# Attention B: the row maxima run 1.44 iterations ahead instead of two

## The chip, the cores and the metric

One core of a Trainium2 chip runs the whole program. The time is device microseconds from start to end of one execution. The kernel is one launch that chains eight blocks of a small hybrid network; the change touches one stage of one of them, the softmax stage of attention B.

## What is computed

The reference applies eight residual blocks, each on the layer norm of x: attention A, feed-forward, attention B, feed-forward, a linear recurrence, a mixture of experts, a delta-rule attention, a mixture of experts. x is 4 x 1024 x 128. Attention B, cut to what matters:

```python
latent = x @ Wc_down
q = (latent @ Wq_up).reshape(Bsz, Tlen, N_HEAD, HEAD_DIM)      # 16 heads of 8
kv = latent @ Wkv_up
k, v = (kv[..., :HEAD_DIM], kv[..., HEAD_DIM:])                # one k and v for all heads
att = jnp.einsum('bthd,bsd->bhts', q, k) * scale
att = jnp.where(causal[None, None], att, -jnp.inf)
att = jax.nn.softmax(att, axis=-1)
y = jnp.einsum('bhts,bsd->bthd', att, v).reshape(Bsz, Tlen, C)
return y @ Wc_proj
```

The softmax needs the maximum of each row of the 1024 x 1024 causal score matrix ahead of the exponentials.

## The kernel before

attend_shared (L1080 on) does the softmax and the sum over values. Its work is 16 iterations (`ITS`): 4 batches by 4 groups of 4 heads, with Q, K and the row maxima of each. An iteration has two independent jobs, and both engines' orders are written out by hand.

**The maxima.** They are made ahead of the scores. `make_rows` (L1194) writes one row block of scores (queries on the partitions) into one of three PSUM banks `rows`; VectorE's `maxima` (L1330) reduces it into `top`, which frees the bank. An iteration has `NUNIT` = 36 row blocks. Blocks 0 to 7 are near ones (the diagonal, for four heads; five matmuls, L1199 and L1201); blocks 8 to 35 are far ones (L1208): of these 8 to 23 are a single matmul of 512 columns and 24 to 35 are two matmuls of 384+128 or 256+256. After block 35 VectorE reduces `top` to `M` (L1348). TensorE turns M (`turn`, L1213) into the bank of block 2, VectorE negates it (`neg`, L1353) and splits it into three bf16 parts (`split`, L1350). Row 2 of the next set may use the bank only after the negation (`turned_is_read`, L1218). SP writes the parts to memory (L1130) and, once they have landed, reads them back as three extra rows of Q (L1133); so a score matmul subtracts the maximum by itself.

**The scores.** `make_scores` (L1176) makes one of nine blocks per iteration in two halves; ScalarE takes the exponential (L1301); `sum_values` (L1221) multiplies by V. TensorE's `iteration` (L1243) has nine steps p = 0 to 8. Step p makes the two halves of score block p+1 (in step 8 block 0 of the next iteration, after `loads`, L1240, has waited for its Q), then sums block p. Between these pieces lie four slots a step, 36 in all, each filled by `some_rows` with one row block: after each half of the scores, and two more in or after the sums (for steps 5 to 8, whose sum is one piece, both after it).

**The distance.** Iteration `it` makes row blocks 0 to 35 of set it+2, and turns M of set it+1 in step 0, behind row 1. Ahead of the loop rows(0) and rows(1) are made whole, 72 blocks, with turn(0) between. Iterations 14 and 15 make no rows. VectorE's `iteration` (L1363) has maxima 0 and 1 of it+2, then split(it+1), then maxima 2 to 35. SP's `iteration` (L1135) waits for all rows of it+1, loads Qm and Km of it+3 (`load_rows`, 18 DMAs), waits for the scores of it-1, loads Q and K of it+1 (18 DMAs), waits for the split, then writes and reads the maxima (`send_and_load`, L1126).

Of the kernel before, what the change touches and what calls it, by code (L numbers as in the profile page):

```python
# [407 lines left out]
ITS = B * HG  # L408
# [649 lines left out]
NUNIT = TB + 4 * len(FAR_ROWS)  # L1058
UNITS = range(NUNIT)
# [9 lines left out]
NB = len(BLOCKS)  # L1069
# [3 lines left out]
             [(2, 1), (4, 0), (4, 1)], [(5, 0)], [(6, 0)], [(7, 0)], [(8, 0)]]  # L1073
LAST_SUM = [max(p for p in range(NB) for q, _ in SUM_ORDER[p] if q == i) for i in range(NB)]
LOW_SUMS = 3
SUM_LAG = 1


def attend_shared(nc, name, V, OT, C, scale, load, nload, mx):


    with Stage(nc, name) as st:
# [14 lines left out]
        NR = 3  # L1097
# [23 lines left out]
        @block.sync  # L1121
        def _(sp):
            def load_rows(it, u):
                load(sp, Qm, Km, it, u, s_loadm[u])

            def send_and_load(it, u):  # L1126

                load(sp, Q, K, it, u, s_load[u])
                sp.wait_ge(s_split, it * NSTEP + NSTEP)
                sp.dma_start(mx[:, bass.ds(it, 1), :, :].squeeze(1).rearrange("i j (k q) -> (j k) i q", q=P),  # L1130
                             parts[:, :, :]).then_inc(s_mx, 16)
                sp.wait_ge(s_mx, it * 16 + 16)
                sp.dma_start(Q[QC:QC + PARTS, u, :, :], mx[:, bass.ds(it, 1), :, :].squeeze(1)).then_inc(s_load[u], 16)  # L1133

            def iteration(r, u, rows_too=True):  # L1135
                it = r * 2 + u
                if rows_too:
                    sp.wait_ge(s_rows, it * NUNIT + 2 * NUNIT)
                    load_rows(it + 3, 1 - u)
                sp.wait_ge(s_scores, it * (2 * NB) + SC0)  # L1140
                send_and_load(it + 1, 1 - u)

            load_rows(0, 0)
            load_rows(1, 1)
            sp.wait_ge(s_rows, NUNIT)
            load_rows(2, 0)
            sp.wait_ge(s_ones, 1)
            send_and_load(0, 0)
            with sp.Fori(0, LAST - 1) as r:
                iteration(r, 0)  # L1150
                iteration(r, 1)
            iteration(LAST - 1, 0)
            iteration(LAST - 1, 1, rows_too=False)
            iteration(LAST, 0, rows_too=False)
# [17 lines left out]
        def _(pe):  # L1172
# [45 lines left out]
            def turned_is_read(it):  # L1218
                pe.wait_ge(s_split, it * NSTEP + 1)
# [20 lines left out]
            def loads(r, u):  # L1240
                pe.wait_ge(s_load[u], (nload + 1) * 16 * (r + 1))

            def iteration(r, u, final=False, rows_too=True):  # L1243
                it = r * 2 + u
                units = iter(range(NUNIT if rows_too else 0))

                def some_rows(n):
                    for _ in range(n):
                        c = next(units, None)
                        if c == 0:  # L1250
                            pe.wait_ge(s_loadm[u], nload * 16 * (r + 2))
                        if c == NR - 1:
                            turned_is_read(it + 1)
                        if c is not None:
                            make_rows(it + 2, u, c)

                for p in range(NB):
                    i = p + SUM_LAG
                    ahead = (it, u, i) if i < NB else (it + 1, 1 - u, i - NB)
                    scored = i < NB or not final  # L1260
                    if i == NB and scored:
                        loads(r + u, 1 - u)
                    if scored:
                        make_scores(*ahead, 0)
                    some_rows(1)
                    if scored:
                        make_scores(*ahead, 1)
                    some_rows(1)
                    if p == 0 and not final:
                        turn(it + 1)  # L1270
                    sum_values(it, u, p, some_rows)
                    some_rows(2 if len(SUM_ORDER[p]) == 1 else 1)
                some_rows(NUNIT)

            pe.sem_inc(s_scores, SC0)
            pe.sem_inc(s_sum, SU0)
            for it in range(2):
                pe.wait_ge(s_loadm[it], nload * 16)
                if it:
                    turn(0)  # L1280
                    turned_is_read(0)
                for c in range(NUNIT):
                    make_rows(it, it, c)
            loads(0, 0)
            for i in range(SUM_LAG):
                for h in range(2):
# [1 line left out]
            with pe.Fori(0, LAST) as r:  # L1288
                iteration(r, 0)
                iteration(r, 1)  # L1290
            iteration(LAST, 0, rows_too=False)
            iteration(LAST, 1, final=True, rows_too=False)

        @block.scalar
        def _(act):
# [33 lines left out]
        def _(dve):  # L1329
# [32 lines left out]

            def iteration(r, u):  # L1363
                it = r * 2 + u
                maxima(it + 2, UNITS[0:NR - 1])
                dve.wait_ge(s_mx, it * 16 + 16)
                split(it + 1)
                maxima(it + 2, UNITS[NR - 1:])

            dve.sem_inc(s_read, NR)  # L1370
            maxima(0, UNITS)
            split(0)
            maxima(1, UNITS)
            with dve.Fori(0, LAST) as r:
                iteration(r, 0)
                iteration(r, 1)
            dve.wait_ge(s_mx, 16 * (ITS - 1))
            split(ITS - 1)

# [1206 lines left out]
```

## Time and profile before

| | us |
|---|---|
| runs of the kernel before | 2183.29 median of 3 (2182.9 to 2191.57) |
| the profiled execution | 2182.73, span 2180.9 |
| TensorE busy | 1885.7 (86%) |
| VectorE busy | 1439.9 (66%) |
| ScalarE busy | 1039.3 (48%) |
| exponentials of attention B (L1301) | 282.4, 288 of 1022 ns |
| maxima of single rows blocks (L1343) | 298.3, 640 of 526 ns |
| maxima of near blocks (L1336) | 85.9, 128 of 690 ns |

The busy time of TensorE includes modelled ends of pipelined matmuls, so the start of one matmul to the start of the next is the better measure of cost. A time in brackets behind an instruction is the idle time of its engine just before it and what ended it. The granted clock of TensorE is given as a share of 2.4 GHz: 1.00 or 0.50.

### The profile page before, as it was taken

What the parts mean: (1) busy time and instruction counts of PE and PEld (TensorE: products, weight loads), DVE (VectorE), ACT (ScalarE), POOL (GpSimd) and SP (SyncE); (2) the same over time, 40 slices, a digit from 0 to 9 for tenths busy, and PEclk for the clock granted to TensorE, in tenths of its full rate; (3) what the DMA queues carried; (4) which work ended last, traced back from release to release, by engine and by line L of the source; (5) the groups of instructions that cost most, each with busy time, mean ns of one, the idle gap of its engine ahead of it and who ended that gap; (6) DMA issues with size and microseconds to landing.
All of it is one profiled execution on the core that took longest, in us unless ns stands there. A gap on an engine that the chain in (4) does not pass through costs nothing. (4 is left out here: it accounts for less than half of the span.)

```text
span 2180.9 us, 42557 instructions
## 1 busy us (share of the span) xinstructions
PE 1885.7 (86%) x15254; PEld 1162.9 (53%) x15254; DVE 1439.9 (66%) x3231; ACT 1039.3 (48%) x1441; POOL 507.7 (23%) x458
## 2 busy tenths in 40 slices
PE   5489998988859999999998786799996899679998
PEld 3244434455523444444444554577663899567776
DVE  5267777764438888888872446688784664657787
ACT  2178888844331656565566435233334332423333
POOL 0100000000230000000000020366864425126666
PEclk9789999998875999999999898899997999879999
DMA  4400000000042133223310001000000000000000
GB/s 108 99 19 14 22 16 20 15 3 1 2 100 52 37 53 52 45 44 55 55 30 2 1 2 40 1 1 1 1 1 11 1 1 1 1 1 11 11 11 11
DMA packets 47801, 51.89 MB, mean 24 GB/s; under 512 B 12284, under 2 KB 30860, under 8 KB 47636
## 3 DMA queue, kind: packets, MB, share of 16 engines
q1 hardware_dynamic: 45872, 50.19, 11.7%
q8 instruction: 68, 1.11, 0.2%
q14 instruction: 49, 0.40, 0.1%
q10 hardware_dynamic: 1812, 0.18, 0.1%
HBM read 37.63 MB, written 12.71 MB: 23 GB/s over the span
## 5 line engine op out<-in xcount | busy, mean ns | idle before, releaser
L1862 POOL TENSOR_TENSOR X<-X,moe_part 128x512 f32<-128x512 f32 x256 | 324.8, 1269 | 208.7 <-DVE moe_part L1817 207.1
L1301 ACT ACTIVATE attn2s_Pr<-attn2s_scores 128x1024 f32<-128x1024 f32 x288 | 282.4, 1022 | 177.7 <-PE attn2s_scores L1189 120.1
L1343 DVE TENSOR_REDUCE attn2s_top<-attn2s_rows 128x1 f32<-128x512 f32 (+3 forms) x640 | 298.3, 526 | 54.4 <-PE attn2s_rows L1208 52.9
L1730 PEld LDWEIGHTS moe_y<-experts_w2T,moe_glu 128*128 128x128 f32 x2048 | 268.0, 192 | 121.5 <-issue 119.0
L733 ACT ACTIVATE attn0s_Pr<-attn0s_scores 128x1024 f32<-128x1024 f32 x288 | 279.2, 1022 | 65.6 <-PE attn0s_scores L667 65.5
L1787 ACT ACTIVATE moe_glu<-moe_limited 128x512 f32<-128x512 f32 x256 | 160.7, 629 | 265.7 <-DVE moe_limited L1808 265.7
L1721 PE MATMUL moe_h<-XnT,experts_w1T 128*128 128x512 f32 x512 | 266.9, 604 | 22.8 <-PEq L54 22.8
L1730 PE MATMUL moe_y<-experts_w2T,moe_glu 128*128 128x128 f32 x2048 | 269.3, 275 | 0.5 <-ACT moe_glu L1787 0.5
L1808 DVE TENSOR_SCALAR moe_limited<-moe_h,experts_b 128x512 f32<-128x512 f32 x256 | 192.1, 750 | 70.9 <-PE moe_h L1721 69.9
L667 PE MATMUL attn0s_scores<-attn0s_Q,attn0s_K 32*128 32x128 f32 (+3 forms) x2304 | 169.3, 409 | 58.3 <-ACT attn0s_Pr L733 24.1
L751 DVE TENSOR_SCALAR attn0s_Pr<-attn0s_Pr 128x1024 f32<-128x1024 f32 x224 | 155.5, 694 | 67.0 <-ACT attn0s_Pr L733 64.5
L1817 DVE TENSOR_TENSOR moe_part<-moe_y,routes 128x512 f32<-128x512 f32 x256 | 176.9, 691 | 34.2 <-PE moe_y L1730 1.7
L1208 PE MATMUL attn2s_rows<-attn2s_Km,attn2s_Qm 72*128 72x512 bf16 (+3 forms) x640 | 169.8, 334 | 3.8 <-DVE attn2s_top L1343 2.1
L667 PEld LDWEIGHTS attn0s_scores<-attn0s_Q,attn0s_K 32*128 32x128 f32 x2304 | 88.8, 190 | 150.1 <-ACT attn0s_Pr L733 116.4
L1236 PE MATMUL attn2s_summed<-attn2s_Pr,attn2s_Vs 128*32 128x128 f32 (+3 forms) x2304 | 166.2, 389 | 0.7 <-ACT attn2s_Pr L1301 0.7
L695 PE MATMUL attn0s_summed<-attn0s_Pr,attn0s_Vs 128*32 128x128 f32 (+3 forms) x2304 | 155.0, 388 | 1.0 <-DVE attn0s_Pr L751 1.0
L1189 PE MATMUL attn2s_scores<-attn2s_Q,attn2s_K 75*128 75x512 bf16 (+3 forms) x640 | 133.9, 317 | 1.6 <-ACT attn2s_Pr L1301 0.8
L1208 PEld LDWEIGHTS attn2s_rows<-attn2s_Km,attn2s_Qm 72*128 72x128 bf16 x640 | 53.8, 98 | 127.1 <-DVE attn2s_top L1343 83.6
L1169 POOL COPY attn2s_Vs<-attn_V 128x64 f32 x16 | 3.7, 236 | 497.6 <-PE attn2s_summed L1236 497.2
L1336 DVE TENSOR_REDUCE attn2s_top<-attn2s_rows 128x4 f32<-128x512 f32 x128 | 85.9, 690 | 45.8 <-PE attn2s_rows L1201 44.6
L749 DVE SCALAR_TENSOR_TENSOR attn0s_Pr<-attn0s_Pr,c_cap 128x1024 f32<-128x1024 f32 x64 | 75.5, 1222 | 39.4 <-ACT attn0s_Pr L733 39.4
L695 PEld LDWEIGHTS attn0s_summed<-attn0s_Pr,attn0s_Vs 128*32 128x32 f32 x2304 | 56.1, 110 | 76.9 <-DVE attn0s_Pr L751 42.9
(358 smaller groups left out, 2649.0 us busy)
## 6 DMA issues: line engine op xcount, KB each, us to landing
attn2s_Qm<-attn_qc SPq DMA_DIRECT2D x144, 64.0 KB
attn2s_Q<-attn_qc SPq DMA_DIRECT2D x144, 64.0 KB
attn0s_K<-attn_k SPq DMA_DIRECT2D x64, 48.0 KB
attn0s_Q<-attn_q SPq DMA_DIRECT2D x64, 48.0 KB
attn_qc<-attn2p_parts SPq DMA_DIRECT2D x8, 384.0 KB
attn2s_Km<-attn_kc SPq DMA_DIRECT2D x144, 16.0 KB
attn2s_K<-attn_kc SPq DMA_DIRECT2D x144, 16.0 KB
X<-in_L_attn_a_x_dram SPq DMA_DIRECT2D x8, 256.0 KB, 5.4
```

What stands on the lines that cost most here:

```text
L667: mm = pe.matmul(scores[:, half(n, j // 2), j % 2, at:at + w], K[rows, u, kb * P:(kb + 1) * P], Q[rows, u, q0:q0 + w], start=True, stop=True)
L695: mm = pe.matmul(summed[32 * j:32 * j + 32, q0 // GW, q0 % GW:q0 % GW + w], Vs[:, u, kb, j, :], Pr[:, n % NPR, j, at:at + w], start=(i in ...
L733: act.activation(Pr[:, n % NPR, 2 * h:2 * h + 2, :], scores[:, half(n, h), :, :], ACT.Exp, scale=scale).then_inc(s_exp, 1)
L1208: mm = pe.matmul(rows[:, c % NR, at:end], Qm[:, u, j, qb * P:(qb + 1) * P], Km[:, u, 0, kb * P:(kb + n) * P], start=True, stop=True)
L1236: mm = pe.matmul(summed[32 * j:32 * j + 32, q0 % GW:q0 % GW + w], Vs[:, u, kb, :], pr, start=(n == 0 and p in (0, LOW_SUMS)), stop=True, s ...
L1301: act.activation(Pr[:, (NB * u + i) % NPR, 2 * h:2 * h + 2, :], scores[:, h, :, :], ACT.Exp, scale=scale).then_inc(s_exp, 1)
L1343: ins = dve.reduce_max(top[:, j, qb, kb // 4 + 1:kb // 4 + 2], rows[:, c % NR, at:end], AX_X)
L1721: pe.matmul(h[:, n % 2, :], EX.w1T[:, e, :], XnT[:, g * GW:(g + 1) * GW], start=True, stop=True).then_inc(s_h, 1)
L1730: mm = pe.matmul(y[:, n % RING, i, :], glu[:, n % RING, i * P:(i + 1) * P], EX.w2T[:, e, :], start=True, stop=True)
L1808: dve.tensor_scalar(limited[:, n % RING, :], h[:, n % 2, :], EX.b1[:, n % E:n % E + 1], LIMIT, ALU.add, ALU.min).then_inc(s_lim, 1)
L1817: dve.tensor_tensor(part[:, n % RING, :, :], y[:, n % RING, :, :], r, ALU.mult).then_inc(s_part, 1)
L1862: pool.tensor_tensor(xt, xt, part[:, n % RING, :, :], ALU.add).then_inc(s_sum, 1)
```

## The change

`EARLY_ROWS` = 16 splits each set of 36 row blocks. Iteration `it` now makes blocks 16 to 35 of set it+1 in slots 0 to 19, then blocks 0 and 1 of set it+2, turns M of it+1 (the turn takes a slot of its own, now in step 5), then blocks 2 to 15 of set it+2. Ahead of the loop rows(0) is made whole and rows(1) up to block 15, with turn(0) behind row 1 of set 1. Iteration 14 makes blocks 16 to 35 of set 15. VectorE follows in the same order. SP does send_and_load(it+1) ahead of load_rows(it+3), in the loop and ahead of it.

```diff
+EARLY_ROWS = 16
...
             def iteration(r, u, rows_too=True):
                 it = r * 2 + u
+                sp.wait_ge(s_scores, it * (2 * NB) + SC0)
+                send_and_load(it + 1, 1 - u)
                 if rows_too:
                     sp.wait_ge(s_rows, it * NUNIT + 2 * NUNIT)
                     load_rows(it + 3, 1 - u)
-                sp.wait_ge(s_scores, it * (2 * NB) + SC0)
-                send_and_load(it + 1, 1 - u)
...
             load_rows(0, 0)
             load_rows(1, 1)
+            sp.wait_ge(s_ones, 1)
+            send_and_load(0, 0)
             sp.wait_ge(s_rows, NUNIT)
             load_rows(2, 0)
-            sp.wait_ge(s_ones, 1)
-            send_and_load(0, 0)
...
-            def iteration(r, u, final=False, rows_too=True):
+            def iteration(r, u, final=False, early_too=True):
                 it = r * 2 + u
-                units = iter(range(NUNIT if rows_too else 0))
+                late = [] if final else list(range(EARLY_ROWS, NUNIT))
+                early = list(range(EARLY_ROWS)) if early_too else []
+                turned = [final]
 
                 def some_rows(n):
                     for _ in range(n):
-                        c = next(units, None)
-                        if c == 0:
-                            pe.wait_ge(s_loadm[u], nload * 16 * (r + 2))
-                        if c == NR - 1:
-                            turned_is_read(it + 1)
-                        if c is not None:
+                        if late:
+                            make_rows(it + 1, 1 - u, late.pop(0))
+                        elif not turned[0] and (not early or early[0] == NR - 1):
+                            turn(it + 1)
+                            turned[0] = True
+                        elif early:
+                            c = early.pop(0)
+                            if c == 0:
+                                pe.wait_ge(s_loadm[u], nload * 16 * (r + 2))
+                            if c == NR - 1:
+                                turned_is_read(it + 1)
                             make_rows(it + 2, u, c)
...
-                    if p == 0 and not final:
-                        turn(it + 1)
...
-            for it in range(2):
-                pe.wait_ge(s_loadm[it], nload * 16)
-                if it:
-                    turn(0)
-                    turned_is_read(0)
-                for c in range(NUNIT):
-                    make_rows(it, it, c)
+            pe.wait_ge(s_loadm[0], nload * 16)
+            for c in range(NUNIT):
+                make_rows(0, 0, c)
+            pe.wait_ge(s_loadm[1], nload * 16)
+            for c in range(NR - 1):
+                make_rows(1, 1, c)
+            turn(0)
+            turned_is_read(0)
+            for c in range(NR - 1, EARLY_ROWS):
+                make_rows(1, 1, c)
...
             def iteration(r, u):
                 it = r * 2 + u
+                maxima(it + 1, UNITS[EARLY_ROWS:])
                 maxima(it + 2, UNITS[0:NR - 1])
                 dve.wait_ge(s_mx, it * 16 + 16)
                 split(it + 1)
-                maxima(it + 2, UNITS[NR - 1:])
+                maxima(it + 2, UNITS[NR - 1:EARLY_ROWS])
 
             dve.sem_inc(s_read, NR)
             maxima(0, UNITS)
+            maxima(1, UNITS[0:NR - 1])
             split(0)
-            maxima(1, UNITS)
+            maxima(1, UNITS[NR - 1:EARLY_ROWS])
             with dve.Fori(0, LAST) as r:
                 iteration(r, 0)
                 iteration(r, 1)
+            maxima(ITS - 1, UNITS[EARLY_ROWS:])
```

## Rows read from the trace of the kernel before

**Rows 1.** Busy time by stretch: opening, one loop period, iteration 14 (no rows).

```profile
core 0: us, PE busy (x) PEld busy (x) DVE busy (x) ACT busy (x) POOL busy (x), PEclk, DMA share, GB/s
643.20:668.10 24.90, 20.75 (x80) 6.89 (x81) 23.03 (x49) 0.00 (x0) 0.00 (x0) 0.64 0.15 26
...
762.20:793.50 31.30, 30.21 (x283) 13.80 (x281) 25.59 (x56) 18.59 (x21) 0.24 (x1) 1.00 0.30 48
...
1137.70:1157.40 19.70, 19.30 (x193) 7.34 (x193) 1.48 (x6) 16.57 (x19) 0.00 (x0) 1.00 0.09 14
```

**Rows 2.** Timeline, weight loads of far row blocks: start, duration, engine, line, operation.

```profile
655.00 0.10 PEld L1208 LDWEIGHTS attn2s_rows<-attn2s_Km,attn2s_Qm 72*128 72x128 bf16 x1 [0.50 <-DVE attn2s_top L1343]
655.60 0.11 PEld L1208 LDWEIGHTS attn2s_rows<-attn2s_Km,attn2s_Qm 72*128 72x128 bf16 x1 [0.49 <-DVE attn2s_top L1343]
...
661.11 0.13 PEld L1208 LDWEIGHTS attn2s_rows<-attn2s_Km,attn2s_Qm 72*128 72x128 bf16 x2 [0.53 <-DVE attn2s_top L1343]
661.77 0.13 PEld L1208 LDWEIGHTS attn2s_rows<-attn2s_Km,attn2s_Qm 72*128 72x128 bf16 x2 [0.53 <-DVE attn2s_top L1343]
```

**Rows 3.** Timeline of VectorE: maxima of the 28 far blocks of set 1.

```profile
676.20 17.60 DVE L1343 TENSOR_REDUCE attn2s_top<-attn2s_rows 128x1 f32<-128x512 f32 x40
```

**Rows 4.** Timeline of TensorE: the first masked score of iteration 0.

```profile
692.27 0.63 PE L1181 MATMUL attn2s_scores<-attn2s_Q,attn2s_K 75*128 75x512 bf16 x1
```

**Rows 5.** Waits of TensorE, 702 to 1137 us: total, times, longest.

```profile
PE attn2s_rows L1199 <- DVE attn2s_neg L1353: 12.0, 13, 1.1
```

**Rows 6.** Timeline of TensorE: a turn in the loop and row 2 behind it.

```profile
762.38 0.27 PE L1216 MATMUL attn2s_rows<-c_ident,attn2s_M 128*32 128x128 f32 x1
...
764.31 0.39 PE L1199 MATMUL attn2s_rows<-attn2s_Km,attn2s_Qm 72*128 72x128 bf16 x4 [1.08 <-DVE attn2s_neg L1353]
```

**Rows 7.** Timeline of VectorE: negation and last cast of the last split.

```profile
1138.12 0.28 DVE L1353 TENSOR_SCALAR attn2s_neg<-attn2s_rows 32x128 f32<-32x128 f32 x1 [0.45 <-PE attn2s_rows L1216]
...
1139.56 0.21 DVE L1357 CAST attn2s_parts<-attn2s_rest 32x128 bf16<-32x128 f32 x1
```

**Rows 8.** Timeline of TensorE in iteration 0: starts of step 2 and step 5.

```profile
707.28 0.38 PE L1181 MATMUL attn2s_scores<-attn2s_Q,attn2s_K 75*128 75x512 bf16 x1
...
717.19 0.60 PE L1189 MATMUL attn2s_scores<-attn2s_Q,attn2s_K 75*128 75x512 bf16 x2
```

**Rows 9.** Timeline of TensorE in iteration 14: steps 0, 2, 5, 8, and the turn.

```profile
1135.99 1.04 PE L1189 MATMUL attn2s_scores<-attn2s_Q,attn2s_K 75*128 75x384 bf16 x8
1137.73 0.28 PE L1216 MATMUL attn2s_rows<-c_ident,attn2s_M 128*32 128x128 f32 x1 [0.70 <-DVE attn2s_M L1348]
...
1140.94 0.39 PE L1181 MATMUL attn2s_scores<-attn2s_Q,attn2s_K 75*128 75x512 bf16 x1
...
1148.37 1.04 PE L1189 MATMUL attn2s_scores<-attn2s_Q,attn2s_K 75*128 75x512 bf16 x4
...
1154.57 0.39 PE L1181 MATMUL attn2s_scores<-attn2s_Q,attn2s_K 75*128 75x512 bf16 x1
```

**Rows 10.** SP's queue: first of 36 loads; maxima written, read once landed; the same later.

```profile
1011.22 0.28 SPq L1394 DMA_DIRECT2D attn2s_Qm<-attn_qc  x1
...
1026.12 0.34 SPq L1130 DMA_DIRECT2D attn_mx<-attn2s_parts  x1
1033.35 0.27 SPq L1133 DMA_DIRECT2D attn2s_Q<-attn_mx  x1
...
1109.52 0.34 SPq L1130 DMA_DIRECT2D attn_mx<-attn2s_parts  x1
1111.03 0.25 SPq L1133 DMA_DIRECT2D attn2s_Q<-attn_mx  x1
```

**Rows 11.** Timeline of TensorE: a near row block, and the scores behind it.

```profile
703.72 0.39 PE L1199 MATMUL attn2s_rows<-attn2s_Km,attn2s_Qm 72*128 72x128 bf16 x4
...
704.16 0.60 PE L1189 MATMUL attn2s_scores<-attn2s_Q,attn2s_K 75*128 75x256 bf16 x4
```

**Rows 12.** Busy time by stretch in step 0 of iteration 0 (columns as above).

```profile
701.00:702.00 1.00, 1.00 (x17) 0.46 (x7) 0.86 (x5) 0.00 (x0) 0.00 (x0) 0.50 0.55 76
```

More of the change, by code:

```diff
@@ L1273, in iteration @@
                 some_rows(NUNIT)
+                assert turned[0] and not late and not early
             pe.sem_inc(s_scores, SC0)
             pe.sem_inc(s_sum, SU0)
-            for it in range(2):
-                pe.wait_ge(s_loadm[it], nload * 16)
-                if it:
-                    turn(0)
-                    turned_is_read(0)
-                for c in range(NUNIT):
-                    make_rows(it, it, c)
+            pe.wait_ge(s_loadm[0], nload * 16)
[8 more added lines that the diff above has]
+                make_rows(1, 1, c)
             loads(0, 0)
@@ L1290, in _ @@
                 iteration(r, 1)
-            iteration(LAST, 0, rows_too=False)
-            iteration(LAST, 1, final=True, rows_too=False)
+            iteration(LAST, 0, early_too=False)
+            iteration(LAST, 1, final=True, early_too=False)
         @block.scalar
```

## The prediction

> **What bounds the kernel now.** I read the spans first, then busy time by stretch, then the order of instructions in the stretches where the change acts. Attention B's softmax stage (attend_shared) runs from about 632 to 1178 us of the span and has three regimes. In its opening, before any score is made, VectorE is the bound: it is busy 23.0 of 24.9 us at the row maxima, with TensorE at half clock and short of free banks [rows 1]. In the loop TensorE is the bound: 30.2 of 31.3 us busy at full clock, VectorE 25.6, ScalarE 18.6 [rows 1]. In the two last iterations no rows are made: 19.3 of 19.7 us of TensorE, ScalarE 16.6 (which there takes turns with it), VectorE 1.5 [rows 1]. So the opening has work of VectorE that nothing covers, and the end has VectorE idle. One loop period is 31.3 us.
>
> **Part 1, the opening: twenty far rows leave it.** Before, rows(0) and rows(1) are both made whole, 72 row blocks, before the first score. After, rows(1) stops at block 16. Blocks 16 to 35 are 8 blocks of 512 columns and 12 made of two pieces (384+128 or 256+256). TensorE can issue one only as VectorE frees a bank, so the distance from weight load to weight load is VectorE's price: 0.60 us for a 512 block, 0.66 us for a two-piece one [rows 2]. Check: 16 x 0.597 + 12 x 0.663 = 17.5 us, and the 40 reductions of one set's far blocks take 17.60 us [rows 3]. What leaves is 8 x 0.597 + 12 x 0.663 = 12.7 us. The first score now starts at 692.27 [rows 4]; it should start near 679. The bounds here are narrow, 12 to 13.5.
> The turn of M(0) also moves from ahead of row 0 of set 1 to behind row 1. Two row blocks then fill the latency of M, turn and negation, in which TensorE stood before. Two blocks cost VectorE about 1.3 us and the turn's round trip is some 0.8, so 0.5 us is gained (between 0 and 0.8). Sum of the opening: -13.2 us.
> Can the first score be later for another reason? It needs Q and K of iteration 0 and the maxima from memory. SP issues those loads earlier than before (send_and_load(0) ahead of load_rows(2)), and the chain of the maxima starts at about 670: start of the negation to the end of the last cast 1.65 us [rows 7], a write that took 1.5 us with an empty queue [rows 10] and a read of the same 24 KB, which no row times and I take at 1.5 to 2.1, so it ends near 675, ahead of 679. Nothing is charged. load_rows(2), pushed behind that chain, is issued at about 673 to 680 and wanted at some 695: covered by 14 us.
>
> **Part 2, the loop: the stall at the turn.** Before, TensorE waits for the negation each time: 12.0 us in 13 waits, mean 0.92 [rows 5]; by issue times the hole is a little larger, 1.0 us (the turn at 762.38, sixteen small matmuls of 0.6 us, the next row at 764.31 [rows 6]). The reason is that VectorE is still at the maxima of rows 0 and 1 when the turn is done. After, the turn stands behind row 1 and a whole sum_values of step 5 (1.0 us), so VectorE is free when it ends. But in step 5 both remaining slots come one after the other, turn and then row 2, whose wait is for that negation: nothing is between them. The clean turn shows the price: turn at 1137.73 [rows 9], negation at 1138.12 for 0.28 us [rows 7], about 0.12 us more to reach TensorE, so 0.77 us from turn to row, less the turn's own 0.2: a hole of 0.57 us. The gain is 1.0 - 0.57 = 0.43 us in 13 iterations; iteration 0, which had no such wait, gains 0.57 us of it. 13 x 0.43 - 0.57 = 5.0 us. Bounds: 0 (VectorE late at the new place too) and 1.0 x 13 = 13 us (no hole at all).
> Instructions are the same in number, so the rest of TensorE's load stays: a far row costs it 0.21 us (three steps with twelve far rows take 717.19 - 707.28 = 9.91 us [rows 8], without rows 1148.37 - 1140.94 = 7.43 us [rows 9]), a near row 0.44 us (703.72 to 704.16 [rows 11]). VectorE has 0.60 to 0.66 x 4 = 2.4 to 2.65 us per step against TensorE's 2.8 or more, so far rows first and near rows in steps 5 to 7 find free banks; the three rows that end an iteration wait for maxima of rows three earlier, done by then. Cost nothing; if VectorE lagged by a block there, it would be up to 0.3 us an iteration.
>
> **Part 3, the transfer of the maxima moves near to its use.** This is the step that could turn the sign. Before, split(it+1) is at the start of iteration it and SP is busy issuing 36 loads from 1011.22 on; the write of the maxima then queues behind them and takes 7.2 us (1026.12 to 1033.35) [rows 10], and nobody cares, since the scores need it some 10 us later. After, the split is in step 5, and step 8 needs the result. Count from the turn: 0.39 to the negation, 1.65 for the split [rows 7], 1.5 us for a write with nothing ahead (1109.52 to 1111.03) [rows 10], and 2.1 for the read at the upper end: 5.7 us; with 0.7 more for a write with stragglers ahead, 6.4. TensorE meanwhile: hole and row 2 = 0.77 + 0.44; step 6 = 2.0 + 4 x 0.44 = 3.8; step 7 = 2.0 + 0.44 + 3 x 0.21 = 3.1 (2.07 us for a step without rows is 1154.57 - 1148.37 over three [rows 9]); 8.1 us. Slack 1.7 to 2.4 us. Is the queue empty then? SP issues the 36 loads of the next buffers from 0.39 + 1.65 + 1.5 = 3.6 us after a turn; in the row such a set and the write behind it had passed 22.1 us after the first load (1011.22 to 1033.35 [rows 10]); so the queue is empty at most 26 us after a turn, and the next write comes at 30.8 + 2.0 = 33. I charge nothing in the loop.
> The order of SP's two halves is swapped: load_rows(it+3) now waits behind the maxima's chain, its 18 DMAs go out in step 7 and after, and its rows are wanted 22 us later. Also nothing.
> The Trainium skill, "DMA: Bandwidth & Descriptors", section "Rules for kernel authors", speaks against the change: issue a DMA early, compute, and wait for it late. Taken by itself it would have the maxima written at the start of an iteration, as now; no row here shows the stall that it would foresee.
>
> **Part 4, iteration 14 gets twenty rows.** From step 0 to step 5 it takes 12.38 us without rows [rows 9], 0.70 of it a hole before the turn, 0.2 the turn. After: 12.38 - 0.9 + 20 x 0.21 = 15.6. In step 5 the turn comes right after row 35 and one group of scores, so it waits for the last maximum: a hole of 0.70 as now [rows 9], up to 0.9, plus 0.2 for the turn. From the turn to step 8 there are only 5.7 us of work, against a chain of 5.7 to 6.4: 0 to 0.7 us. Sum: +3.2 + 1.1 + 0.1 = +4.4 us (bounds 3.5 and 5.5). Iteration 15 is unchanged.
>
> **Sum.** -13.2 - 5.0 + 4.4 = -13.8 us. The profiled execution's time is 2182.73 us (span 2180.9), 0.56 under the median of the runs; its own forecast is 2168.9, and that of the median is 2183.29 - 13.8 = 2169.5 us, -0.63%.
>
> **The rivals.**
> A. The loop gains nothing: the new place costs as much as the old one, because the row that waits is directly behind the turn. For it: the hole of 0.57 us is certain, and any lag of VectorE at that point adds to it. Against: VectorE has a whole sum_values to catch up. -13.2 + 4.4 = -8.8: 2174.5 us, within 0.5%.
> B. The clock. The first scores run at half clock: a masked score matmul takes 0.63 us [rows 4] against 0.38 [rows 8], and the granted clock is still 0.50 at 701 to 702 us [rows 12]. Ahead of them stand the far rows, in which TensorE issues one block in each 0.6 us and fell from 1.00 to 0.50. If, with eight instead of 28 such blocks ahead, the scores begin at the high clock, some 9 us of half-speed work shrink to about 5.5: another -3.5 us, 2166.0 us. Against: the opening's mean clock is 0.64 although TensorE is busy 20.75 of 24.9 us in it [rows 1], so sparse rows do not hold it up. The Trainium skill, "TensorE: Matmul & The Clock Gate", section "HAM oscillation — how this bites in real kernels", has the clock fall in idle stretches between bursts and each burst begin slow again; by it the first scores gain only where the sparse stretch ahead of them is short enough.
> C. Slower: the maxima's write is not alone in the queue. If loads of the next buffers are still under way at the turn, the write takes up to 7.2 us as in the loop of before [rows 10], say 6.2, and the chain 0.39 + 1.65 + 6.2 + 2.1 = 10.3 us, against 8.1 of cover: a stall of 2.2 us in each of 14 iterations, +31, so 2183.3 - 13.8 + 31 = about 2200 us. It decides from a write of 4.0 us (where the stall begins) and turns the sign from 5.0 us. For it: the writes of the loop took 5 us and more. Against: the 7 us between the end of the loads and the write.
> D. The order isn't as read, the stage's length stays: 2183. The pieces (late blocks on both engines, turn ahead of row 2, splits) agree in the diff, so this is small.
>
> **How the numbers follow.** Forecast with all steps 0.57, A 0.20, B 0.13, C 0.06, D 0.04. A difference under 0.5% (10.9 us) is about what a measurement of this kernel can't tell from none. The forecast's -13.8 has some chance (a sixth of its own) to land above -10.9, by the bounds of parts 2 and 4; so faster 0.48 + 0.13 + a little of A = 0.64, same 0.20 + 0.09 and D = 0.30, slower 0.06. Range: down to B with more of the loop's hole gone, -20, 2163; up to A with part 4 at its upper bound and an opening of 12, -6, 2177.5.
>
> **What would show it.** Right: the first masked score near 679 us; VectorE busy in the second last iteration; turns 30.8 us apart; a wait for the negation of about 0.5 us, 14 times; writes of the maxima of 1.5 to 2.2 us; no wait of TensorE for Q from mx. Wrong: turns 31.3 apart (A); granted clock of 1.00 at the first scores (B); a wait of TensorE at step 8 for the load of Q (C); twenty far rows still ahead of the first score (D).

## The result, and the profile after

The changed kernel takes 2178.53 us (median of 20 runs, 2166.47 to 2185.55) against 2184.30 of the kernel before (20 runs, 2179.68 to 2191.57): a ratio of 0.9972, 95% interval 0.9962 to 0.9983, so about 6 us gained where 13.8 were forecast, and just above the stated range. The profiled execution took 2180.28 us (span 2178.5). It enters the stage 0.9 us later than that of before, leaves it 5.0 us earlier, and loses 2.7 us in the output projection behind it (45.2 us from its first matmul to the start of the last group with its weights, against 42.5; the other profiles of this study have 41.7 to 44.5, and the change doesn't touch that stage). The stage itself, from the first row matmul to the first of the projection, fell from 535.3 to 529.4 us: -5.9 us, near the -5.8 between the medians of the runs.

By stretch of the stage. A masked score is a score matmul with a mask matmul behind it, and the mark is the start of the first mask matmul, 0.43 us after that of the score matmul (692.70 us before, 680.38 after); step 8 begins with the masked scores of the next iteration:

| stretch | before | after | difference | forecast |
|---|---|---|---|---|
| first row to first masked score | 49.5 | 36.2 | -13.2 | -13.2 |
| first masked score to step 8 of iteration 0 | 33.2 | 38.3 | +5.0 | +0.6 |
| thirteen periods, iterations 1 to 13 | 406.5 | 403.8 | -2.8 | -5.6 |
| step 8 of iteration 13 to step 8 of 14 | 22.3 | 27.35 | +5.0 | +4.4 |
| the rest | 23.8 | 23.8 | 0 | 0 |

The busy time by stretch: the opening's first set, one period, and iteration 14. It answers to [rows 1].

```profile
core 0: us, PE busy (x) PEld busy (x) DVE busy (x) ACT busy (x) POOL busy (x), PEclk, DMA share, GB/s
644.10:669.10 25.00, 22.44 (x91) 8.06 (x91) 23.19 (x50) 0.00 (x0) 0.00 (x0) 0.64 0.26 52
772.50:803.50 31.00, 30.48 (x285) 13.93 (x281) 25.62 (x55) 18.72 (x20) 0.24 (x1) 1.00 0.33 49
1126.10:1149.50 23.40, 22.57 (x218) 9.42 (x216) 16.97 (x42) 15.96 (x18) 0.00 (x0) 1.00 0.13 18
```

VectorE has moved its work: 17.0 us of it now lie in iteration 14, where it had 1.5. The timeline of TensorE in the changed kernel, answering to [rows 4], [rows 6] and [rows 9]: the first score, a turn with row 2 behind it, step 8 of iteration 0, the turn of iteration 14 and its step 8.

```profile
679.95 0.63 PE L1182 MATMUL attn2s_scores<-attn2s_Q,attn2s_K 75*128 75x512 bf16 x1
...
710.37 0.28 PE L1217 MATMUL attn2s_rows<-c_ident,attn2s_M 128*32 128x128 f32 x1
711.17 0.39 PE L1200 MATMUL attn2s_rows<-attn2s_Km,attn2s_Qm 72*128 72x128 bf16 x4 [0.52 <-DVE attn2s_neg L1363]
...
718.42 0.38 PE L1182 MATMUL attn2s_scores<-attn2s_Q,attn2s_K 75*128 75x512 bf16 x1
...
1143.66 0.28 PE L1217 MATMUL attn2s_rows<-c_ident,attn2s_M 128*32 128x128 f32 x1 [0.70 <-DVE attn2s_M L1358]
...
1149.54 0.39 PE L1182 MATMUL attn2s_scores<-attn2s_Q,attn2s_K 75*128 75x512 bf16 x1
```

The waits of TensorE from 702 to 1137 us, answering to [rows 5]: 0.52 us each, where 0.92 stood.

```profile
PE attn2s_rows L1200 <- DVE attn2s_neg L1363: 7.3, 14, 0.5
```

The queue of SP in iteration 0, answering to [rows 10]: the write of the maxima lands in 1.5 us, 3.7 us after the turn the read is out, and no wait stands at step 8.

```profile
712.58 0.36 SPq L1131 DMA_DIRECT2D attn_mx<-attn2s_parts  x1
714.09 0.26 SPq L1134 DMA_DIRECT2D attn2s_Q<-attn_mx  x1
```

What stands out is the clock. Busy time by stretch from the first scores on, changed kernel:

```profile
680.00:688.00 8.00, 7.25 (x35) 2.81 (x33) 2.67 (x5) 5.27 (x5) 0.00 (x0) 0.50 0.55 85
688.00:696.00 8.00, 8.00 (x51) 2.98 (x48) 3.58 (x6) 2.05 (x2) 0.00 (x0) 0.50 0.23 37
696.00:700.00 4.00, 4.00 (x16) 1.60 (x18) 1.35 (x4) 1.31 (x2) 0.00 (x0) 0.55 0.00 0
700.00:704.00 4.00, 4.00 (x61) 2.32 (x56) 3.86 (x12) 3.18 (x4) 0.00 (x0) 1.00 0.00 0
```

TensorE is at 1.2 GHz (0.50) until 699.6 us, 19.2 us after the first masked score at 680.38, although from 688 us on it has work all the time. In the kernel before it reached 2.4 GHz at 702.1 us, 9.4 us after the first masked score at 692.70. The low clock ends at nearly the same time; the scores had started 12 us earlier.

It also begins at nearly the same time. Around the near rows of set 1 the clock is at 1.00 for a moment, and it falls again at 678.2 us before and 679.1 us after. The kernel before, from that fall to the first score and from there to the rise:

```profile
678.20:692.20 14.00, 13.51 (x35) 2.68 (x36) 14.00 (x33) 0.00 (x0) 0.00 (x0) 0.50 0.19 35
692.20:702.00 9.80, 9.05 (x50) 4.32 (x48) 4.14 (x14) 5.27 (x5) 0.00 (x0) 0.50 0.44 71
```

So the low phase is not longer in the changed kernel (20.5 us against 23.9). Before, 14 us of it lay under the far rows of the opening, where VectorE is busy all the time (14.00 of 14.00) and sets the pace. The change took most of these rows out, and 19.2 us of the low phase now lie behind the first masked score instead of 9.4: 9.9 us more at half speed, which is 4.9 us of lost time, where the table has +5.0.

### The profile page after: what moved, and what is told of

Its sections match the earlier page's. It is cut to its first block and busy times, and to the rows that moved or that the text cites. A ratio compares the mean times of both kernels' runs of the same rounds, so it can differ in the third digit from the quotient of the medians.

```text
span 2178.5 us, 42557 instructions
## 1 busy us (share of the span) xinstructions
PE 1889.5 (87%) x15254; PEld 1165.4 (53%) x15254; DVE 1439.9 (66%) x3231; ACT 1039.9 (48%) x1441; POOL 507.8 (23%) x458
## 5 line engine op out<-in xcount | busy, mean ns | idle before, releaser
L695 PEld LDWEIGHTS attn0s_summed<-attn0s_Pr,attn0s_Vs 128*32 128x32 f32 x2304 | 56.1, 110 | 76.6 <-DVE attn0s_Pr L751 42.9
```

The lines of the kernel that those rows point to most:

```text
L695: mm = pe.matmul(summed[32 * j:32 * j + 32, q0 // GW, q0 % GW:q0 % GW + w], Vs[:, u, kb, j, :], Pr[:, n % NPR, j, at:at + w], start=(i in ...
```

## The experiments

Two theories of the +5.0 us of iteration 0 were set against each other. *Clock and rows:* the near rows that stood in steps 0 and 1 are now far ones, and with far rows there the clock rises later. *Order:* the stretch is long by its own order of work. A third, *chance*, is that the clock's rise has no tie to what TensorE does. A fourth, that it depends on how long ago the clock fell, has no run of its own; the table of all profiles bears on it. The other runs test the loop's hole and the transfer's cover.

**Fillers in the opening.**

```diff
             for c in range(NR - 1, EARLY_ROWS):
                 make_rows(1, 1, c)
+                if c >= TB:
+                    filler(c)
...
+            def filler(n):
+                pe.matmul(scores[:, n % 2, n // 2 % 2, :], C["ident_b"][:, :], four(C["neg_qk_b"]), start=True,
+                          stop=True, skip_group_check=True)
```

> The changed kernel, with one extra 512-column matmul of the mask into an idle score bank behind each of the eight far rows of set 1 ahead of the loop (its result is overwritten). The changed kernel has 38.5 us from the first masked score to step 8 of iteration 0 (before: 33.5; a loop period 31.1). Theory clock: iteration 0 is long because it runs at half clock until 699.8 us; the fillers hold TensorE at the high level into the first scores, so the stretch falls to 31 to 34 us and the kernel gains 4 to 7 us on the changed one (ratio to before near 0.994). Rival order: the stretch is long by its own order of work (loads, ScalarE's table, far rows ahead of near ones) or because the extra iteration work is there in any case; then it stays at 38 us and the opening is up to 1 us longer.

Measured: 0.9980 of before (0.9959 to 1.0001), no clear difference from the changed kernel, nor from the kernel before. The fillers did hold the clock at 1.00 into the first scores, but it fell at 685.5 us, in step 0, and came back at 699.2; from the first masked score to step 8 it took 37.05 us, 1.2 less than the changed kernel. So the high clock at the start is not enough: it has to outlive step 0. This alone favours neither side.

**The same order of blocks, near ones last ahead of the loop.**

```diff
+OPENING = list(range(TB, EARLY_ROWS)) + list(range(TB))
...
-            for c in range(NR - 1, EARLY_ROWS):
-                make_rows(1, 1, c)
+            for c in range(NR - 1, EARLY_ROWS):
+                make_rows(1, 1, c, OPENING)
```

> The changed kernel with the sixteen blocks of set 1 ahead of the loop in another order: far blocks 8 to 15 first, near blocks 0 to 7 last, right ahead of the first score. No work is added. Theory clock, and that near rows (five matmuls each, back to back) are what the clock rises on, while far rows one per 0.6 us let it fall: the first score comes up to 1.6 us later (near rows at half clock cost 0.85 us each against VectorE's 0.65), and the clock is high from the first scores on or soon after; first score to step 8 falls from 38.5 to 31 to 34 us, net gain 3 to 6 us on the changed kernel. Rival order: 38 us still. Rival chance (the clock's rise falls at random in iteration 0): the stretch differs from run to run, with no tie to the order.

Measured: 0.9959 of before (0.9938 to 0.9980), runs from 2165.63 to 2182.07. In the profile the clock rose at 675.2 us and stayed:

```profile
671.00:675.00 4.00, 4.00 (x26) 2.75 (x25) 3.36 (x6) 0.00 (x0) 0.00 (x0) 0.50 0.54 76
675.00:679.00 4.00, 2.98 (x19) 1.40 (x17) 2.09 (x4) 1.80 (x2) 0.00 (x0) 0.97 0.53 67
679.00:685.00 6.00, 5.35 (x62) 2.73 (x62) 3.94 (x6) 4.68 (x6) 0.00 (x0) 1.00 0.55 70
685.00:691.00 6.00, 6.00 (x60) 3.04 (x60) 4.71 (x13) 4.07 (x6) 0.00 (x0) 1.00 0.55 69
```

First masked score to step 8 took 30.81 us instead of 38.26, with the same instructions in that stretch, and the stage 522.05 instead of 529.4. The theory *order* is out: with the clock high, the order of the changed kernel costs nothing. That the +5.0 us is time at the low clock is shown by this. But the spread of the runs, and the next profile of the same kernel, show that the clock is not sure to stay high, and the interval overlaps that of the changed kernel.

> Near blocks last ahead of the loop, once more. Two profiles with this order differ: in one the clock stayed high through iteration 0 (30.8 us to step 8), in the other (with the gap) it fell 5 us after the first masked score and stayed low for 27 us (42.9 us). Theory: the near rows bring the clock up ahead of the scores, but steps 0 and 1 with far rows can lose it again, by where the chip's own timing falls: either 31 or 38 to 43 us, nothing between. Rival: 31 us always for this kernel without the gap.

This time (2182.76 us, one run) the clock rose ahead of the scores, fell at 685.0 and came back at 712.3: 43.3 us to step 8. The stretches at the low clock have TensorE busy throughout:

```profile
681.00:685.00 4.00, 2.33 (x28) 1.14 (x27) 1.19 (x2) 3.99 (x5) 0.00 (x0) 1.00 0.53 75
685.00:697.00 12.00, 12.00 (x66) 4.43 (x63) 5.10 (x9) 3.83 (x5) 0.00 (x0) 0.50 0.34 47
697.00:711.00 14.00, 14.00 (x98) 5.94 (x98) 7.46 (x20) 5.35 (x6) 0.00 (x0) 0.50 0.01 1
```

**The changed kernel once more.**

> The changed kernel once more, to see how its clock's rise in iteration 0 varies. Theory: far rows first leave TensorE at half clock for 19 us or more after the first score in this profile too, first masked score to step 8 38 us or more. Rival chance: about 10 us and 33 us this time.

2183.02 us. The clock stayed low until 712.6 us, 35.1 us after the first masked score; 45.5 us to step 8, the stage 536.8 us, 1.5 longer than that of before.

```profile
680.00:712.00 32.00, 31.25 (x184) 12.52 (x183) 14.31 (x32) 13.13 (x14) 0.00 (x0) 0.50 0.16 25
```

So the loss in iteration 0 is 5 us in one profile and 12 in another, which is a good part of the runs' spread of 19 us.

**Near rows back in steps 0 and 1.** The test of the rows: far blocks 8 to 23 of set 1 ahead of the loop, near blocks 0 to 7 and then 24 to 35 in iteration 0.

```diff
+OPENING = list(range(TB, TB + EARLY_ROWS)) + list(range(TB)) + list(range(TB + EARLY_ROWS, NUNIT))
...
-            with pe.Fori(0, LAST) as r:
+            iteration(0, 0, order=OPENING)
+            iteration(0, 1)
+            with pe.Fori(1, LAST) as r:
```

> The changed kernel with set 1 taken in another order: far blocks 8 to 23 ahead of the loop, near blocks 0 to 7 and then 24 to 35 in iteration 0 (TensorE's and VectorE's first two iterations are written out ahead of the loop for it). So steps 0 and 1 of iteration 0 have near rows again, as in the kernel before; the number of blocks ahead of the loop is still 16 and no work is added. The opening loses eight near rows at half clock for eight far ones: first masked score 34.5 to 35.5 us after the first row (changed kernel 36.2). Iteration 0 has sixteen near rows instead of eight, +1.8 us of TensorE at the high clock. Theory clock and rows: the clock rises some 10 us after the first score as in the kernel before, so first masked score to step 8 is 33.2 + 1.8 = 35 us or less. Rival (the clock's rise depends on when the scores start, or on chance, not on which rows stand there): rise 19 us or more after the first score, 40 us.

Measured: 0.9947 of before (0.9926 to 0.9967), four runs within 7.4 us; the interval just touches that of the changed kernel (0.9962 to 0.9983). In the profile the clock rose at 680.3 us, 3.1 us after the first masked score (677.19), and did not fall in the stage's loop:

```profile
676.00:680.00 4.00, 4.00 (x10) 1.20 (x9) 2.09 (x4) 1.24 (x1) 0.00 (x0) 0.50 0.56 85
680.00:684.00 4.00, 3.25 (x40) 1.84 (x39) 1.39 (x2) 3.81 (x5) 0.00 (x0) 0.96 0.55 86
684.00:688.00 4.00, 4.00 (x52) 2.42 (x51) 2.78 (x4) 1.94 (x2) 0.00 (x0) 1.00 0.54 87
```

32.98 us to step 8 although eight more near rows are in it; stage 522.7 us. The number is what *clock and rows* expected, but the order of events is not. The timeline of TensorE around the rise:

```profile
679.75 0.63 PE L1185 MATMUL attn2s_scores<-c_neg_kq_b,c_ident_b 128*128 128x512 bf16 x1
681.13 0.61 PE L1191 MATMUL attn2s_scores<-attn2s_Q,attn2s_K 75*128 75x384 bf16 x4 [0.75 <-ACT attn2s_Pr L1315]
681.58 0.39 PE L1202 MATMUL attn2s_rows<-attn2s_Km,attn2s_Qm 72*128 72x128 bf16 x4
```

The first near row of iteration 0 starts at 681.58, 1.3 us after the rise, so near rows in steps 0 and 1 did not bring it. What TensorE had done was far rows and the first eight score and mask matmuls, and the changed kernel has the same eight at half clock (679.95 to 683.4), and its rise comes 16 us after them. The edit also took the near rows of set 1 out of the opening, and with them the moment at 1.00 there: the clock had been low since 653.0 us, 24.2 us ahead of the first masked score, not 1.2 as in the changed kernel. At most the near rows kept the clock up once it was up.

**The kernel before with near rows last ahead of the loop.**

> The kernel before with the 36 blocks of set 1 ahead of the loop in another order: far blocks first, near blocks 0 to 7 last. Theory clock: the kernel before also starts its scores at half clock (until 701.9 us), and loses what the changed one loses, only less: first masked score to step 8 falls from 33.2 to about 31, the opening is up to 1.6 us longer or equal, net -1 to -2.5 us on before, ratio 0.999. Rival: it loses nothing there, since its near rows come in steps 0 and 1: 33 us again.

Measured: 0.9984 of before (0.9973 to 0.9995). The clock rose at 692.3 us, 1.0 us ahead of the first masked score, and the stretch took 30.52 us instead of 33.24. The kernel before loses 2.7 us in the same place; the change made this loss larger.

All profiles of the study but that of the old order of SP, in one table; "fall" is how long ahead of the first masked score the low phase that ends with that rise began, and "rise" the time from the first masked score to the last rise of the clock in iteration 0 or ahead of it.

| kernel | rows in steps 0 and 1 | fall, us | rise, us | to step 8, us |
|---|---|---|---|---|
| before | near | 14.5 | 9.4 | 33.2 |
| before, near last in the opening | near | 38.5 | 1.0 ahead | 30.5 |
| near in steps 0 and 1 | near | 24.2 | 3.1 | 33.0 |
| the same, gap and table | near | 26.2 | 7.9 | 33.8 |
| near last in the opening | far | 24.9 | 1.1 ahead | 30.8 |
| changed | far | 1.2 | 19.2 | 38.3 |
| changed, again | far | 2.4 | 35.1 | 45.5 |
| gap behind the turn | far | 1.5 | 18.9 | 37.7 |
| 28 early | far, near from step 2 | 8.4 | 18.9 | 38.0 |
| fillers | far | 5.5 behind | 19.2 | 37.0 |
| 12 early | far | 4.8 behind | 32.1 | 44.3 |
| near last, again | far | 5.6 behind | 32.9 | 43.3 |
| near last and gap | far | 5.6 behind | 32.9 | 42.9 |

Two things go together in this table. By rows: the four profiles with near rows in steps 0 and 1 have the rise within 9.4 us; of the nine with far rows one has it ahead of the scores, the other eight take 18.9 us or more. By the last fall: the five profiles whose low phase began 14.5 us or more ahead of the first masked score have the rise within 9.4 us, the eight others take 18.9 us or more, without an exception. No run was made that changes only one of the two.

Neither is a rule for how long it takes. The low phases last from 13.7 to 37.5 us, and two profiles of the changed kernel, nearly alike in both columns, have 20.5 and 37.5 us. In six profiles near rows were made at the low clock in iteration 0, and the rise came 0.4 to 4.6 us after the first of them (4.6 before, 4.1 with gap and table); but in three of the six (changed, again; near last, again; near last and gap) that row came only 27 us or more after the fall, at most 0.6 us ahead of the rise, and in five others (changed, gap behind the turn, fillers, 12 early, near in steps 0 and 1) the rise came ahead of any near row of iteration 0. So what the low clock cost is shown, and what ends it is open.

**28 blocks early.** `EARLY_ROWS = 28`.

> The changed kernel with 28 blocks two iterations ahead and 8 one ahead, so the turn comes in step 2 and near rows fill steps 2 to 4. Opening: 8 two-piece blocks leave it, 8 x 0.66 = 5.3 us and 0.5 for the turn, first masked score 43.6 us after the first row (before 49.5, changed 36.2). Iteration 14: about +2.5 us against before. Theory clock: steps 0 and 1 of iteration 0 have far rows only, but near rows follow from step 2, about 9 us after the first score; the clock rises then and the first stretch is 34 to 36 us, between the 33.2 of before and the 38.3 of the changed kernel. Rival (what counts is where in time the first score falls, not the rows): 38 us or more.

Measured: 2183.37 us, one run. First masked score 43.5 us after the first row, as expected, and iteration 14 +2.1; but the rise of the clock took 18.9 us and the stretch 38.0 us. The theory's number for this kernel was wrong: at half clock step 2 comes some 15 us after the first masked score and not 9, its first near row at 704.24 us, and the rise at 706.2, 1.9 us behind that row. The stage is 1.0 us shorter than before: 6 us of the opening and 2 of the periods (31.12), less 5 in iteration 0 and 2 in iteration 14.

**An empty slot behind the turn.**

```diff
                 def some_rows(n):
                     for _ in range(n):
+                        if pause[0]:
+                            pause[0] = False
-                        if late:
+                        elif late:
...
-                            turned[0] = True
+                            turned[0] = pause[0] = True
...
-                    some_rows(2 if len(SUM_ORDER[p]) == 1 else 1)
+                    some_rows(3 if p == 7 else 2 if len(SUM_ORDER[p]) == 1 else 1)
```

> The changed kernel with an empty slot between the turn and row 2 (scores of step 6 come between), the rows behind it each one slot later and three rows at the end of step 7. The hole of 0.52 us behind each turn is theory's whole remaining wait at this place: with 0.43 us of scores in it, it falls to about 0.1, the loop period from 31.06 to 30.65, 13 or 14 times, -5.5 us on the changed kernel. Rival: the hole only moves (row 5 or the three rows at the end wait for a free bank, or the maxima's chain is late at step 8), period within 0.1 of 31.06.

Measured: 0.9944 of before (0.9923 to 0.9964), period 30.62 us, 0.44 less than the changed kernel's 31.06. The timeline of TensorE: scores now fill what was the hole.

```profile
740.77 0.28 PE L1217 MATMUL attn2s_rows<-c_ident,attn2s_M 128*32 128x128 f32 x1
740.89 0.60 PE L1190 MATMUL attn2s_scores<-attn2s_Q,attn2s_K 75*128 75x512 bf16 x2
741.58 0.39 PE L1200 MATMUL attn2s_rows<-attn2s_Km,attn2s_Qm 72*128 72x128 bf16 x4
```

0.81 us from the turn to row 2, as in the changed kernel (0.80), but with 0.44 us of other work in it. The rival (the hole only moves) is out.

**The old order of SP's two halves.**

```diff
             def iteration(r, u, rows_too=True):
                 it = r * 2 + u
-                sp.wait_ge(s_scores, it * (2 * NB) + SC0)
-                send_and_load(it + 1, 1 - u)
                 if rows_too:
                     sp.wait_ge(s_rows, it * NUNIT + 2 * NUNIT)
                     load_rows(it + 3, 1 - u)
+                sp.wait_ge(s_scores, it * (2 * NB) + SC0)
+                send_and_load(it + 1, 1 - u)
```

> The changed kernel with SP's two halves in the loop in the old order: load_rows(it+3), then send_and_load(it+1). Prediction's part 3 (the maxima's transfer is covered only because the queue is empty at the turn): the 18 row loads are issued from about step 5 on, the write of the maxima queues behind them and Q and K of it+1 come after them too, so TensorE waits at step 8 in each iteration; 7 us or more each, 14 times: 2178 + 100 us or more. Rival: the order doesn't matter, since the loads are done early in both: 2178 us.

Measured: 2423.20 us, one run, +245 on the changed kernel. The queue of SP, then TensorE:

```profile
814.54 0.34 SPq L1131 DMA_DIRECT2D attn_mx<-attn2s_parts  x1
822.39 0.26 SPq L1134 DMA_DIRECT2D attn2s_Q<-attn_mx  x1
```

```profile
802.09 0.28 PE L1217 MATMUL attn2s_rows<-c_ident,attn2s_M 128*32 128x128 f32 x1
...
824.88 0.60 PE L1182 MATMUL attn2s_scores<-attn2s_Q,attn2s_K 75*128 75x512 bf16 x1 [14.57 <-DMA attn2s_Q<-attn_mx]
```

The write goes out 12.5 us after the turn, takes 7.9 us behind 36 loads, and the scores start 2.5 us after the read's issue. 161.1 us are such waits, 13 of them. Most of the rest is put down to the clock, which falls in the waits. Busy time by stretch of one such wait and what follows:

```profile
810.00:825.00 15.00, 0.43 (x3) 0.13 (x2) 1.29 (x2) 0.00 (x0) 0.00 (x0) 0.60 0.40 53
825.00:832.00 7.00, 7.00 (x21) 1.72 (x21) 1.62 (x3) 2.63 (x3) 0.24 (x1) 0.50 0.00 0
832.00:840.00 8.00, 8.00 (x55) 4.00 (x54) 4.85 (x8) 2.91 (x3) 0.00 (x0) 0.50 0.00 0
840.00:850.60 10.60, 10.60 (x48) 3.37 (x47) 4.67 (x11) 3.82 (x5) 0.00 (x0) 0.50 0.00 0
```

Behind this wait TensorE works for over 25 us at 1.2 GHz. Of the 13 periods nine take 44.7 to 48.6 us, three 60.1 to 61.1, and the last 33.5. The Trainium skill, "DMA: Bandwidth & Descriptors", section "Queues, rings and completion order", has each DMA engine take one queue's descriptors in order, which is what the write behind the loads shows.

**12 blocks early**, the turn in step 6. `EARLY_ROWS = 12`.

> The changed kernel with 12 blocks two iterations ahead and 24 one ahead, so the turn comes in step 6. This measures the slack of the maxima's transfer. In the changed kernel the write goes out 2.2 us after the turn, the read 1.5 us later, and step 8 comes 8.05 us after the turn without a wait. Here step 8 comes about 4.9 us after the turn. With a read that takes 2.5 us the chain is 6.2 us: TensorE waits 1.3 us for Q at each step 8, period 31.06 + 1.3 = 32.4. If the read lands in under 1.2 us there is no wait and the period is 31.06. Opening: four blocks of 0.6 us fewer than in the changed kernel, -2.4 us.

Measured: 2197.70 us, one run; periods of 32.1 to 32.4 us, so 1.2 us more than in the changed kernel, and TensorE's waits name the transfer:

```profile
PE attn2s_scores L1182 <- DMA attn2s_Q<-attn_mx: 17.0, 15, 2.0
```

17.0 us in 15 waits is 1.1 us each. With 2.2 us to the write, 1.5 for it and 2.5 for the read, the chain is 6.2 us, against the 8.05 us that the changed kernel leaves: 16 is on the right side of the edge by 1.8 us, 12 is past it.

**Both mends.** Near blocks last ahead of the loop, and the gap.

> Both mends on the changed kernel: near blocks last ahead of the loop, and the empty slot behind the turn. Theory: they act in different places and add up. First masked score to step 8 near 30.5 us (38.3 in the changed kernel, 30.8 with near blocks last alone), loop period 30.62, so the stage is 7.5 + 13 x 0.44 = 13 us shorter than the changed kernel's 529.4: 516 us, and the time about 0.991 of before. Rival: the gain of the near blocks last was a lucky phase of the clock in one profile; then the first stretch is 37 to 38 again and the stage 523.

Measured: 0.9902 of before (0.9886 to 0.9919), median 2166.80 of five runs. The profiled one is its longest, 2174.74 us, with the clock low for 27 us of iteration 0 (42.9 us to step 8, stage 528.1): in that run the rival was right, the near rows' gain was lost. The four others took 2163.15 to 2166.86.

**Near rows in steps 0 and 1, the gap, and ScalarE's table ahead of the stage.**

```diff
+            act.activation(warm[:, :], C["ident"][:, 0:1], ACT.Exp)
             act.sem_inc(s_exp, EX0)
```

> e10_near_in_steps_0_1 with the empty slot behind the turn, and an exponential of one column at the start of the stage, so that ScalarE's table load of 1.28 us is not in the first step. Theory: period 30.62; the 0.75 us wait of TensorE for ScalarE in step 0 gone; stage near 519 us, ratio to before 0.990 to 0.992, with less spread than near blocks last with the gap (2163 to 2175). Rival: the spread stays, since the clock's rise is still by chance.

Measured: 0.9921 of before (0.9903 to 0.9939), median 2166.67 of six runs, 2163.32 to 2172.64; stage 518.55 us in the profile, the shortest of all. The runs spread over 9.3 us, those of near blocks last with the gap over 11.6, which so few runs can't tell apart. Both versions beat the changed kernel and the one before; their intervals overlap, so which is better is open.

## Why the prediction was wrong

*The opening* (part 1) was right to the tenth: 49.03 us to the first score became 35.80. Two of its assumptions held as stated: the maxima's chain ended ahead of the first score, and load_rows(2) behind it was covered.

*The first scores at half clock* is the step that failed. Part 2 gave iteration 0 a difference of +0.6 us, and rival B let the clock only help (-3.5 us, where a clock that was up measured -2.4), since fewer far rows would stand between the last stretch at the high level and the scores. The runs showed the other sign: +5.0 us in one profile of the changed kernel, +12.3 in the other, and about nothing or less only in profiles with an early rise (30.8 to 33.8 us against 33.2). The prediction had the place and the price per microsecond, but took the length of the low phase behind the first score, some 9 us, for a constant that a shorter opening could only cut. What the trace of before holds is a low phase of 23.9 us, of which the opening's far rows covered 14 us free of charge; taking them out laid 19.2 us of 20.5 behind the first masked score. What sets the end of a low phase stays open: the rows in steps 0 and 1 and the time since the last fall vary together in these kernels, the rise in the run made to test the rows came ahead of any near row of iteration 0, and one kernel had 20.5 and 37.5 us. The Trainium skill, "TensorE: Matmul & The Clock Gate", section "HAM oscillation — how this bites in real kernels", lays the low clock to idle stretches between bursts; here it lasted through 8.00 busy us of 8.00, so idle stretches alone don't account for it.

*The hole at the turn* (part 2) was sized right and its gain wasn't: predicted 0.57 us, measured 0.52 to 0.60, against 0.92 to 1.0 before; but the period fell by 0.21 us, from 31.27 to 31.06, not by 0.43. The other 0.2 us went to two gaps that the new order opens. The turn used to stand between row 1 and the sums, and TensorE went through both without a gap, as the timeline of the kernel before shows:

```profile
730.99 0.38 PE L1201 MATMUL attn2s_rows<-c_neg_qk_b,c_ident_b 128*128 128x512 bf16 x1
731.21 0.27 PE L1216 MATMUL attn2s_rows<-c_ident,attn2s_M 128*32 128x128 f32 x1
731.41 0.64 PE L1236 MATMUL attn2s_summed<-attn2s_Pr,attn2s_Vs 128*32 128x128 f32 x16
```

In the changed kernel a row stands right before the sums there (723.54 to 723.85 is 0.31 us, where a row takes 0.22), and the three rows at the end of an iteration make the next one late:

```profile
721.70 0.82 PE L1209 MATMUL attn2s_rows<-attn2s_Km,attn2s_Qm 72*128 72x512 bf16 x3
722.35 0.60 PE L1190 MATMUL attn2s_scores<-attn2s_Q,attn2s_K 75*128 75x384 bf16 x4
722.87 0.39 PE L1209 MATMUL attn2s_rows<-attn2s_Km,attn2s_Qm 72*128 72x512 bf16 x1
723.10 0.60 PE L1190 MATMUL attn2s_scores<-attn2s_Q,attn2s_K 75*128 75x384 bf16 x4
723.54 0.38 PE L1209 MATMUL attn2s_rows<-attn2s_Km,attn2s_Qm 72*128 72x512 bf16 x1
723.85 0.65 PE L1237 MATMUL attn2s_summed<-attn2s_Pr,attn2s_Vs 128*32 128x128 f32 x16
```

722.35 and 0.44 of scores is 722.79, the row comes at 722.87. I had priced these slots at nothing; the two gaps are read from the timeline, no run takes them away. 13 x 0.21 = 2.8 us, where 5.0 stood.

*The transfer of the maxima* (part 3) was right: no wait at step 8, a chain of 6.2 us against 8.05 (its read took 2.5 us, where 1.5 to 2.1 were assumed), and the order of SP's halves, charged at nothing, is what makes it so: the old order costs 245 us. So rival C was excluded for the reason given, the empty queue.

*Iteration 14* (part 4): +5.0 us, in the bounds of 3.5 to 5.5, with the hole before the turn at 0.70.

Together -13.2 + 5.0 - 2.8 + 5.0 = -6.0. In the run whose clock stayed up the stage took 522.05 us, 13.3 less than before: about what was forecast, by a low phase avoided altogether (-2.4) in place of the loop's gain that wasn't there. That the two come out alike is luck.

## What to carry to other kernels

A stretch of work that one engine bounds can hide a low clock of TensorE, and a change that takes this work out lays the low clock bare: ahead of the sum, read where the granted clock last fell and what covers the time until it rises, and take more than one profile of the first iterations. A moved wait is worth its hole only if the slots around it keep their shape; compare the period, not the wait. And where a transfer is moved near its use, what is queued ahead of it at that moment is the first thing to count.

## What the runs showed of the hardware that I had not expected

TensorE stayed at 1.2 GHz for up to 35.1 us after the first masked score while it had work nearly all the time (31.25 us busy of 32.00 at 0.50 in the changed kernel, again; 14.00 of 14.00 in the last stretch shown of near rows last), and with another order of the row blocks it was at 2.4 GHz after 3.1 us. The same kernel, twice profiled, differed by 7.3 us in the stretch to step 8 alone (38.3 and 45.5), and with near rows last by 12.5 (30.8 and 43.3), so a single profile doesn't show what such a start costs.
